# Two batches in turn, with the work between two stages of attention cut into pieces

## The edit

The stages now go layer by layer: layer 0 of batch 0, layer 0 of batch 1, layer 1 of batch 0, and so on, with an `hT`, `h_hi` and `h_lo` for each batch and two slots in the scratch of the values. All 64 pairs (`UNITS`) form one loop. The output projection, layer norms, feed-forward and values of the other batch's stage are done in pieces inside it, at the places named by `POST` and `VALUES`. A pair has four rounds of four steps: the scores, with a max tile after the second to fourth step and ahead of the first, then the weighted values of the same four steps, then pieces that write to the score banks, `pj` or `pv`. The scores of the next round wait until the pieces in their banks were read. Row sums are spread over partitions, inverted and broadcast by DMA for each half of the queries of a pair, GpSimd multiplies, and VectorE adds each output projection to `hT`. The tiles of the max, every fourth query, and their row of 16-byte pieces are as before; their order is by keys now.

```diff
-MAX_AT = [[(0, 10), (0, 11)], [(0, 12), (0, 13)], [(0, 14), (0, 15)], [(1, 0), (1, 1)],
-          [(1, 2), (1, 3)], [(1, 4), (1, 5)], [(1, 6), (1, 7)], [(1, 8), (1, 9)]]
-FIRST_MAX = 10
-BANK_AT = [K0, K1, Q0, SUM_LAST, Q1, SUM_FIRST, None, None]
+FIRST_MAX = 12
+POST = {(0, 3): [("t", 0), ("t", 1)], (1, 1): [("b", 0), ("b", 1)],
+        (1, 3): [("f1", 0), ("f1", 1), ("f1", 2), ("f1", 3)], (2, 3): [("f1", 4), ("f1", 5), ("f1", 6), ("f1", 7)],
+        (3, 1): [("f2", 0)], (3, 3): [("f2", 1)], (4, 1): [("t", 2), ("t", 3)], (4, 3): [("b", 2), ("b", 3)]}
+VALUES = {(5, 2): (0, 2), (5, 3): (2, 6), (6, 1): (6, 8), (6, 2): (8, 10), (6, 3): (10, 14), (7, 1): (14, 16)}
...
+        def pairs_of(n, r):
+            if r == 0:
+                return [(n, 12 + i) for i in range(4)]
+            return [(n + 1, 4 * r - 4 + i) for i in range(4)] if n + 1 < UNITS else []
+
+        def chunks_of(n, r):
+            s, p = n // PAIRS, n % PAIRS
+            extra = []
+            if s:
+                H = 4 + 4 * (s - 1)
+                for kind, i in POST.get((p, r), []):
+                    extra.append((kind, {"t": H + i, "b": H + i, "f1": 8 * (s - 1) + i, "f2": 2 * (s - 1) + i}[kind]))
+            if s < LAST and (p, r) in VALUES:
+                extra += [("v", 16 * (s + 1) + i) for i in range(*VALUES[p, r])]
+            out = []
+            if r == 0 and n:
+                out.append((0, "sum", 2 * n - 1))
+            if r == 2:
+                out.append((0, "sum", 2 * n))
+                if n:
+                    out += [(1, "op", 2 * n - 2), (2, "op", 2 * n - 1)]
+            if r < 2:
+                out += [(i, *e) for i, e in enumerate(extra)]
+                if n + 1 < UNITS:
+                    out += [(3, "proj", 4 * (n + 1) + 2 * r), (PJ, "proj", 4 * (n + 1) + 2 * r + 1)]
+            else:
+                out += [(5 - len(extra) + i, *e) for i, e in enumerate(extra)]
+            return out
...
 @block.tensor
-                for p in range(PAIRS):
-                    n = n0 + p
-                    for d in range(8):
-                        m = [(n + ahead, t) for ahead, t in MAX_AT[d] if p + ahead < PAIRS]
-                        if m:
-                            max_pair(*m[0])
-                        scores(n, 2 * d)
-                        scores(n, 2 * d + 1)
-                        if m:
-                            max_pair(*m[1])
-                        if d:
-                            weighted_values(n, d - 1)
-                        elif p:
-                            weighted_values(n - 1, 7)
-                        bank_use(n, p, d)
+            for n in range(UNITS):
+                for r in range(4):
+                    pairs = pairs_of(n, r)
+                    if pairs:
+                        max_pair(*pairs[0])
+                    for i in range(4):
+                        for where, kind, k in chunks:
+                            if i < 2 and where in (2 * i, 2 * i + 1):
+                                pe.wait_ge(*freed(kind, k))
+                        scores(n, 4 * r + i)
+                        if i and pairs:
+                            max_pair(*pairs[i])
+                    weighted_values(n, r)
+                    chunks = chunks_of(n, r)
+                    for where, kind, k in chunks:
+                        if where == PJ:
+                            if in_pj:
+                                pe.wait_ge(*freed(*in_pj))
+                            in_pj = kind, k
+                        end_of_round(kind, k, bank[where])
...
 @block.scalar
+            for n in range(UNITS):
+                s, p = n // PAIRS, n % PAIRS
+                for r in range(4):
+                    for i in range(4):
+                        exps(n, 4 * r + i)
+                    if r % 2:
+                        evacuate(n, r // 2)
+                    if s and (p, r) == (1, 0):
+                        ln_rsqrt(4 * s)
+                        ln_rsqrt(4 * s + 1)
+                    if s and (p, r) == (4, 2):
+                        ln_rsqrt(4 * s + 2)
+                        ln_rsqrt(4 * s + 3)
+                    if 0 < s < LAST and (p, r) == (5, 0):
+                        h_high(s + 1)
+                    for where, kind, k in chunks_of(n, r):
+                        end_of_round(kind, k, bank[where])
...
 @block.vector
+            for n in range(UNITS):
+                s, p = n // PAIRS, n % PAIRS
+                for r in range(4):
+                    pairs = pairs_of(n, r)
+                    for m, t in pairs[:2]:
+                        max_reduce(m, t)
+                    if r == 1 and n:
+                        reciprocals(2 * n - 1)
+                    if r == 3:
+                        reciprocals(2 * n)
+                    for m, t in pairs[2:]:
+                        max_reduce(m, t)
+                    head0_sums(n, r)
+                    if s and (p, r) in ((1, 0), (4, 2)):
+                        for i in range(2):
+                            ln_stats(4 * s + p // 4 * 2 + i)
+                    if s and (p, r) in ((1, 1), (4, 3)):
+                        for i in range(2):
+                            ln_norm(4 * s + p // 4 * 2 + i)
+                    if 0 < s < LAST and (p, r) == (5, 0):
+                        h_low(s + 1)
...
+                    for where, kind, k in chunks_of(n, r):
+                        if kind == "proj":
+                            lo_half(k, bank[where])
+                        elif kind == "op":
+                            add_projected(k, bank[where])
...
 @block.gpsimd
+            for n in range(UNITS):
+                s, p = n // PAIRS, n % PAIRS
+                for r in range(4):
+                    if n and r == 0:
+                        normalise(2 * n - 2)
+                    if n and r == 2:
+                        normalise(2 * n - 1)
+                    if r % 2 == 0:
+                        first_sums(n, r, 0)
+                        first_sums(n, r, 1)
+                        more_sums(n, r, 1, 2)
+                        more_sums(n, r, 1, 3)
+                    else:
+                        more_sums(n, r, 0, 0)
+                        more_sums(n, r, 0, 1)
+                        for i in range(4):
+                            more_sums(n, r, 1, i)
+                    if r == 2 and n + 2 < UNITS:
+                        split_w(n + 2)
```

More of the change, by code:

```diff
@@ new lines, in spread_reciprocals @@
+            def spread_reciprocals(c):
+                half = c % 2
+                sp.wait_ge(rc_done, c + 1)
+                sp.dma_start(rec_dram[c % 4].rearrange("h (k e) -> (h k) e", e=8), rcp[:, half, :]).then_inc(rec_out, 16)
+                sp.wait_ge(rec_out, 16 * (c + 1))
+                need(sp, norm_done, c - 1)
+                for h in range(2):
+                    sp.dma_start(rb[64 * h:64 * h + 64, half, :],
+                                 rec_dram[c % 4, h:h + 1, :].broadcast_to([64, HALF])).then_inc(rb_in, 16)
@@ new lines, in final_inputs, with results @@
+            def final_inputs(b):
+                need(sp, fin_done, 2 * b)
+                sp.dma_start(st_x, a["xT"].rearrange("d (b n) -> d b n", b=BATCH)[:, b, :]).then_inc(fin_in, 16)
+                sp.dma_start(st_g, g_dram[b]).then_inc(fin_in, 16)
+            def results(b):
+                for half in range(2):
+                    hs = slice(half * HALF, (half + 1) * HALF)
+                    sp.wait_ge(fin_done, 2 * b + half + 1)
+                    sp.dma_start(out_t.rearrange("d (b n) -> d b n", b=BATCH)[:, b, hs], hT[:, b, hs]).then_inc(res_out, 16)
@@ L368, in _ @@
-            sp.wait_ge(res_out, BATCH * 16)
+            sp.wait_ge(ready0, 3)
+            load_c(0)
+            load_w(1)
+            sp.wait_ge(row_ready, 5)
+            load_k_rows(0)
+            load_w(2)
+            load_v(0)
+            max_rows(0, 0)
+            sp.wait_ge(gfin, 1)
+            load_wo(0)
+            load_ffn(0)
+            for n in range(UNITS):
+                s, p = n // PAIRS, n % PAIRS
+                more = n + 1 < UNITS
+                if more:
+                    load_c(n + 1)
+                    load_k_rows(n + 1)
+                if n:
+                    spread_sums(2 * n - 1)
+                max_rows(n, 1)
+                if n:
+                    spread_reciprocals(2 * n - 1)
+                if more:
+                    load_v(n + 1)
+                    max_rows(n + 1, 0)
+                spread_sums(2 * n)
+                spread_reciprocals(2 * n)
+                if n + 3 < UNITS:
+                    load_w(n + 3)
+                if s % 2 == 0 and s and p == 0:
+                    load_wo(s // 2)
+                if s % 2 == 0 and s and p == 5:
+                    load_ffn(s // 2)
+                if s % 2 == 1 and s < LAST and p == 0:
+                    load_wv((s + 1) // 2)
+                if s == LAST and p == 0:
```

(218 more changed lines are left out.)

764 lines of the change are left out of this document (281 added, 483 removed).

## The computation

```python
xn = layernorm(x)                                   # x: 2 batches, 1024 tokens, 128 wide
h = xn
for i in range(4):                                  # layers; 16 heads of 64
    q, k, val = split(h @ W_qkv[i]); kr = r @ W_r[i]
    AC = einsum('bqhd,bkhd->bhqk', q + u, k)
    BD = einsum('bqhd,khd->bhqk', q + v, kr)
    prob = softmax((AC + BD) / 8)
    vec = einsum('bhqk,bkhd->bqhd', prob, val)
    h = layer_norm(h + vec @ W_o[i], ln1_g[i], ln1_b[i])
    h = layer_norm(relu(h @ W_ff1[i] + b_ff1[i]) @ W_ff2[i] + b_ff2[i], ln2_g[i], ln2_b[i])
g = silu(mixture_of_experts(xn))                    # 8 experts, the best 2 weighted
return x + h * g
```

## Where the time went without the edit

| what | before |
|---|---|
| time, median of 3 (lowest to highest) | 3908.36 us (3907.94 to 3922.42) |
| the profiled execution: time, span | 3926.41 us, 3924.6 us |
| busy: PE, DVE, ACT, POOL | 3546.7, 2530.1, 1660.1, 1959.6 us |
| mean granted TensorE clock | 0.959 |
| scores (L484), first and last start | 302.7, 3855.9 us |
| h_hi (L733, opens a stage), first and last start | 262.3, 3467.2 us |

### One profiled run, no edit

The page is one execution under the profiler, slowest core; times in us unless marked ns, Lnnn a source line. Parts: engine busy times, 40 slices in busy tenths (PEclk is TensorE's granted clock), DMA queues, the critical chain, the costliest instruction groups (busy, mean ns, idle before and its releaser), DMA issues.

```text
span 3924.6 us, 52231 instructions
## 1 busy us (share of the span) xinstructions
PE 3546.7 (90%) x18144; PEld 1947.5 (50%) x18144; DVE 2530.1 (64%) x6082; ACT 1660.1 (42%) x2151; POOL 1959.6 (50%) x1479
## 2 busy tenths in 40 slices
PE   5988999799988999799996999979998899979998
PEld 4765554455535554355544555345553555445553
DVE  6866776477746776477754777457764677647775
ACT  4764443344424444244433444234442444334442
POOL 2235665266633666066632666236661566516662
PEclk9999999899989999899998999789998999989999
DMA  3231110211012110211103110031102111021110
GB/s 118 69 120 50 43 36 5 96 38 50 24 45 75 38 38 20 98 38 38 36 3 119 40 49 23 7 107 43 38 18 79 42 49 41 5 96 38 40 34 19
DMA packets 191231, 192.23 MB, mean 49 GB/s; under 512 B 49036, under 2 KB 158736, under 8 KB 189936
## 3 DMA queue, kind: packets, MB, share of 16 engines
q1 hardware_dynamic: 181464, 154.29, 13.1%
q10 hardware_dynamic: 9504, 34.61, 2.2%
HBM read 148.67 MB, written 38.60 MB: 48 GB/s over the span
## 4 chain that ended last, share of the span: by engine, by line
PE 68%; DVE 14%; POOL 4%; issue 3%; ACT 2%; DMA 1%; SPq 0%; POOLq 0%; DVEq 0%; ACTq 0%
PE sc L484 19%; PE pv L498 19%; PE mxp L467 11%; PE pj L454 6%; DVE acc L952 5%; DVE junk L935 5%; POOL acc L1053 3%; PE pj L505 2%; PE sc L614 2%; PE pv L599 2%; PE pj L599 2%; ACT q_hi L704 1%; PE sc L587 1%; DVE probs L819 1%; DMA q_row<-m_hi 1%
## 5 line engine op out<-in xcount | busy, mean ns | idle before, releaser
L935 DVE CUSTOM_DVE_ANT_0 junk<-mxp,c_all 128x512 f32<-128x512 f32 x2048 | 1331.8, 688 | 890.6 <-PE mxp L467 878.6
L1053 POOL TENSOR_TENSOR acc<-acc,probs 128x512 f32<-128x512 f32 x1024 | 1321.6, 1296 | 907.0 <-DVE acc L952 685.2
L724 ACT ACTIVATE probs<-sc 128x1024 f32<-128x1024 f32 x1024 | 999.9, 1025 | 855.2 <-PE sc L484 833.9
L498 PE MATMUL pv<-probs,v_slot 128*64 128x512 f32 x4096 | 990.0, 605 | 0.0
L467 PE MATMUL mxp<-k_hi,q_hi 64*128 64x512 f32 x2048 | 568.2, 549 | 134.6 <-DVE mx L935 90.7
L952 DVE TENSOR_TENSOR acc<-acc,probs 128x512 f32<-128x512 f32 x512 | 574.4, 1122 | 102.7 <-POOL acc L1046 31.4
L467 PEld LDWEIGHTS mxp<-k_hi,q_hi 64*128 64x128 f32 x2048 | 318.0, 306 | 523.5 <-DVE mx L935 224.5
L1046 POOL TENSOR_TENSOR acc<-probs 128x512 f32<-128x512 f32 x256 | 399.8, 1581 | 353.1 <-ACT probs L724 353.1
L498 PEld LDWEIGHTS pv<-probs,v_slot 128*64 128x64 f32 x4096 | 249.0, 136 | 425.1 <-issue 390.4
L484 PE MATMUL sc<-q_hi,k_hi 64*128 64x512 f32 x2048 | 413.5, 398 | 42.4 <-DMA q_row<-m_hi 42.4
L484 PE MATMUL sc<-q_hi,k_lo 64*128 64x512 f32 x2048 | 409.6, 394 | 0.0
(11 more groups left out here) (198 smaller groups left out, 3500.5 us busy)
## 6 DMA issues: line engine op xcount, KB each, us to landing
c_all<-c_scratch SPq DMA_DIRECT2D x128, 512.0 KB, 4.8
v_scratch<-big ACTq DMA_DIRECT2D x64, 512.0 KB, 2.6
v_slot<-v_scratch SPq DMA_DIRECT2D x64, 512.0 KB, 4.2
big<-route_scratch SPq DMA_DIRECT2D x8, 1024.0 KB, 6.9
w_raw<-in_W_qkv SPq DMA_DIRECT2D x64, 128.0 KB, 2.2
w_raw<-in_W_r SPq DMA_DIRECT2D x64, 64.0 KB, 2.1
big<-in_W_qkv SPq DMA_DIRECT2D x8, 512.0 KB, 3.7
w_o<-in_W_o SPq DMA_DIRECT2D x8, 512.0 KB, 6.4
```

The source lines that it names most:

```text
L498: last = nc.tensor.matmul(pv[64 * h:64 * h + 64, :], v_slot[:, s, kt, 64 * h:64 * h + 64], probs[:, step % 4, h, :], start=(kt == 0), stop ...
L724: nc.scalar.activation(probs[:, step % 4, :, :], sc[:, r:r + 2, :], ACT.Exp, scale=SCALE).then_inc(exp_done, 1)
L935: nc.vector.tensor_tensor_reduce(junk[:, h, :], mxp[:, h, :], c_all[:, s, h, c * HALF:(c + 1) * HALF], -1.0, 3.0e38, ALU.add, ALU.min, mx[ ...
L1053: nc.gpsimd.tensor_tensor(acc[:, half, h, :], acc[:, half, h, :], probs[:, step % 4, h, :], ALU.add).then_inc(add_done[half][h], 1)
```

## Forecast, written ahead of the run

The prediction took TensorE to bound the attention loop and a serial chain through all engines the stage boundaries. It summed 3908 - 364 - 50 - 25 + 84 + 51 = 3604 us, range 3500 to 3740 us.

## On the chip

Slower: a run takes 0.53% more time than it did.

| what | before | after |
|---|---|---|
| time, median (lowest to highest) | 3908.88 us (3907.94 to 3922.42), 4 runs | 3932.94 us (3930.93 to 3934.64), 4 runs |
| the profiled execution's span | 3924.6 us | 3930.0 us |
| busy: PE, DVE, ACT, POOL | 3546.7, 2530.1, 1660.1, 1959.6 us | 3499.8, 2524.2, 1700.7, 2135.3 us |
| mean granted TensorE clock | 0.959 | 0.975 |

The change made the kernel 0.5% slower: the ratio is 1.0053, with a 95% interval of 1.0031 to 1.0076. I had forecast 3604 us. What is clear of that is that the forecast gain of 305 us did not come.

The account below looks back on a forecast made before the run.

Parts of the forecast that it names:

- the max-tile waits, 91 us, mostly go too: In the attention loop: a score tile between two max tiles removes most of 91 us of waits; 50 us counted as gain.
- Waits at the ends of rounds: At the end of each of 256 rounds: new waits of 0.2 us each, 51 us in all, counted as loss.
- the reuse of the score banks: Pieces use score banks; VectorE's in-order work delays the copies freeing them: 12 us a boundary, 0.2 us a round lost.
- The boundary's gain: At seven of eight stage boundaries: removing the serial chain gives back about 52 us each, 364 us, against 84 us of waits.
- the sum of the pieces' work: Boundary work joining TensorE's stream in the loop: projections, feed-forward, value matmuls, transposes and first max tiles, 56 us at most.
- The last boundary: After the last attention: 89 us stay serial, but most normalising and output projections come earlier, 25 us less.
- The way to slower that I named: Every round's end exposes an eviction and VectorE work ahead, 2.5 us: 640 us, kernel 4193 us; slower by over 0.5% 0.05.

## Looking back

### Why the prediction was wrong

**The main cause of the outcome.** The change put three of the four max tiles of a round one score step apart, where two score steps or the weighted values of two steps had lain between any two. A max tile has one buffer: the next can start only when VectorE has reduced both heads of the last, and that cycle takes 2.03 us, while a tile and one score step fill 1.38 us of TensorE. With nothing but the places of the tiles changed back to wider gaps, the kernel took 3743.5 us in place of 3932.9: the spacing costs 190 us, far more than the whole loss of 24. The reverse shows it too: the kernel before, with the second tile of each double step moved between its two score steps, took 4254.5 us beside 3929.6.

**The step that failed: "the max-tile waits, 91 us, mostly go too, because a score tile now lies between two max tiles".** I counted 50 us of gain. TensorE's waits for VectorE's reductions rose from 90.7 to 212.1 us, and the spacing cost 190 us. What failed is the reason: one score step is too short to cover the two reductions. The prediction set no length of that step against them. By the busy times it looks long enough: the four groups of score matmuls, each listed with about 0.4 us, add up to 1.6 us, and with a tile of 0.45 us that fills about the 2.03 us of the cycle. But the groups overlap: they start 0.23 us apart, and the step takes 0.93 us, less than the two reductions of 0.69 + 0.60 us. The prediction also missed that the kernel before was arranged to cover them: it had two score steps, 1.86 us, on one side of a tile and two steps of weighted values, 1.87 us, on the other. Of the 329 us by which I was out, 190 came back when the tiles were spaced.

**Waits at the ends of rounds, put at 0.2 us each, 51 us: of that order, from another cause.** A pair of heads without pieces of a boundary takes 51.0 us, before it was 45.0. Of these 6.0 us, 1.9 are the two output projections that moved in (1.91 us in the chain of waits), 2.8 the spacing (48.2 us with the tiles spaced), and 1.4, or 0.35 us a round, went when one of VectorE's two row-sum adds of a round was given to GpSimd as well (46.8 us). So what holds these rounds beside the spacing is VectorE's list, which runs the adds between two tiles, rather than the reuse of the score banks, which I had feared. In the whole kernel that add was worth 38 us, since pairs with pieces hardly gained.

**The boundary's gain, put at 52 - 12 = 40 us for each of seven: right in kind, too high.** The 108 us that I took for a boundary hold some work that every pair has, its projections and max tiles; beyond eight plain pairs of 45.0 us a stage had 95 us of boundary. That serial stretch is gone. The output projections cost 15 us a stage (8 x 1.9). The pieces cost 46 us in the kernel after, where they share their rounds with the waits of the max tiles, and 52 us with the tiles spaced and the add moved (a stage of 426.4 us less eight pairs of 46.8). So 28 to 34 us are left for each boundary. With 28, the terms close, as an estimate from the windows of one stage: 190 for the spacing, 38 for the add, 7 x 12 = 84 for the boundaries and 17 for the last one are the 329 us; the forecast's 50 us of gain and 51 us of waits in the rounds cancel, as they do in that kernel's plain pair (46.8 = 45.0 + 1.9, rounded). In the sum of the pieces' work, 14.6 us of feed-forward is more than the eight groups of 0.9 us named there; it comes out with the two groups of 3.70 us from the same rows, so this is not where the boundary went wrong.

What makes the pieces dear is open in part. With the tiles spaced they cost 44 us a stage (429.8 less eight pairs of 48.2), of which 15 and 12 lie in the two pairs with the layer norms (63.0 and 60.4 us). TensorE's wait for the normalised tokens, which the other batch's attention was to hide, stayed: 82.5 us in 27 times, beside 88.9 in 28 before. With the statistics moved behind the evictions the kernel gained 11 us, not the 33 to 63 I expected, but the waits for the reductions grew by 35 us at the same time; so their place in the lists is neither shown to matter nor shown not to.

**The last boundary, put at 25 us less: 8 us.** From the last exp to the end it took 67.9 us and takes 60.1. What left it was largely matmul work (PE busy 49.9 and 33.4 us); the serial chain stayed, at a granted clock of 0.72 in place of 0.87.

**The way to slower that I named** was an exposed eviction at the end of each round, 2.5 us, and 4193 us. The larger loss has another place: it sits between the max tiles inside a round, and with the cost of the pieces it cancels the gain at the boundaries. At the ends of rounds VectorE's work is exposed, but with 0.35 us a round and not 2.5.

The Trainium skill, Perfetto Trace Analysis, section Optimizing Tensor Performance, says that independent matmul groups should rotate through PSUM banks, so that the eviction of one overlaps the matmuls of the next. The traces agree: the max tiles, which have one buffer for both heads, make TensorE wait 212.1 us once they stand close.

### What to carry to other kernels

When matmuls of several groups interleave, read how long a step takes from the distance of its starts in the timeline; the busy times of overlapping groups may not be added (here 1.6 us for a step of 0.93). Before an order is changed, write down the cycle of every single-buffered tile, producer, consumer and hand-overs, and check that each gap of the new order covers it. Work that is moved off a serial boundary into a full loop still takes time there (61 of the 95 us here), and a new order of that loop can cost as much as the move gains: time the two parts of such a change apart.

### What the runs showed of the hardware

VectorE's row-sum add of two SBUF tiles of 128x512 often slows when GpSimd runs beside it, and its max reduction does not. In the kernel with the max tiles of TensorE spaced wider, the timeline has two adds in 3.02 us beside adds of GpSimd, and elsewhere two in 1.49 us; over the kernel one add takes 0.676 us at least, 1.305 in the median and 1.781 at most. The reduction, which reads PSUM and SBUF, stays between 0.675 and 0.694 us in all its 2048 runs. All 322 adds over 0.8 us had GpSimd work beside them, and the 91 adds with none took 0.685 to 0.694 us; 99 adds with GpSimd beside them for some of their time were not slowed. Of the reductions 1456 had GpSimd work beside them for at least half their time. The timeline (start, length, line, what, count) of VectorE and GpSimd:

```profile
1545.93 4.38 POOL L1145 TENSOR_TENSOR acc<-acc,probs 128x512 f32<-128x512 f32 x3
...
1547.84 3.02 DVE L1018 TENSOR_TENSOR acc<-acc,probs 128x512 f32<-128x512 f32 x2
...
1605.41 1.28 POOL L1145 TENSOR_TENSOR acc<-acc,probs 128x512 f32<-128x512 f32 x1
...
1606.91 1.49 DVE L1018 TENSOR_TENSOR acc<-acc,probs 128x512 f32<-128x512 f32 x2
```

The first GpSimd row runs to 1550.31 and covers most of the two slow adds; the second ends at 1606.69, just ahead of the two fast ones. The Trainium skill, GPSIMD Engine Reference, section Specifications, has GpSimd's way to SBUF shared with VectorE, with contention when a VectorE instruction has two SBUF inputs; the numbers here agree.
